# Fixed places for the PSUM stages of a Mamba block's schedule, and the three later taps of a chunk in one run

## What was changed

The loop that shifts stages is gone. Every stage of the shared bank and every borrowed one gets its steps, its reader and, if it borrows, its bank by hand. In detail: z 1 of batch 0 moves ahead of the first scan, in the place of thirteen warming transposes, and z 2 moves from a borrowed bank to the shared one; the normalising of x for batch 1 moves from ScalarE to GpSimd ahead of the first scan; xt of later batches moves some six scans earlier; `in`, `z`, `xp`, `dt`, `o` and `yt` get new positions, some with their steps apart; dt\*u of chunks 1 to 3 is multiplied on GpSimd and transposed one pass ahead of its use and no longer all at the end of the batch before; both silu episodes of a batch move by 3.6 to 5.2 scans (batch 0: the second alone, by 4). The three taps that follow a chunk's first stand 0.01 positions apart, so that no scan lies between them, where they stood 0.7 apart.

```diff
--- before.py
+++ after.py
@@ -199,25 +199,28 @@
                 put(pos + pace * step, "pe", kind, j, b, step)
 
 
-
-        waiting = []
-
-        def put_shared(pos, kind, j, b, lag, reader="act", pace=0.8):
-            waiting.append((pos, len(waiting), kind, j, b, lag, reader, pace))
-
-
         borrowed = {}
 
         lent = {}
 
-        def put_borrowed(pos, kind, j, b, lag, bank, pace=0.8):
-
-            q, unit = int(pos // PASS), pos % PASS
-            s = 1 if bank < 4 else 2 if unit < 8 else 4
-            borrowed[kind, j, b] = (bank, q * PASS + (12 if s == 1 else 2 if s == 2 else 8))
-            lent.setdefault((q + 1 if s == 1 else q, s), []).append((kind, j, b))
-            put_stage(pos, kind, j, b, pace)
-            put(pos + lag, "act", kind, j, b)
+        def put_at(kind, j, b, steps, read, reader="act", bank=None):
+
+
+            if bank is not None:
+                q, unit = int(steps[0] // PASS), steps[0] % PASS
+                s = 1 if bank < 4 else 2 if unit < 8 else 4
+                borrowed[kind, j, b] = (bank, q * PASS + (12 if s == 1 else 2 if s == 2 else 8))
+                lent.setdefault((q + 1 if s == 1 else q, s), []).append((kind, j, b))
+            for step, pos in enumerate(steps):
+                put(pos, "pe", kind, j, b, step)
+            put(read, reader, kind, j, b)
+            if kind == "in":
+                for delay in range(1, TAPS):
+                    put(read + 0.9 + 0.01 * delay, "dve", "tap", j, b, delay)
+            elif kind == "o":
+                put(read + 0.5, "sp", "o", j, b)
+            elif kind == "xp":
+                put(read + 0.1, "sp", "xp", j, b)
 
         def first_prologue():
             put(-99, "act", "exp_table")
@@ -245,11 +248,11 @@
             put(-90.3, "act", "ada", 1, 0)
             put(-87.1, "pe", "ada_t", 1, 0)
             put(-86.5, "dve", "ada_gate")
-            put(-87.05, "pe", "warm", 4)
-            put(-86.9, "pe", "warm", 9)
             put(-84.2, "pe", "warm", 2)
             put_stage(-88, "z", 0, 0, 0.1)
             put(-89.41, "act", "z", 0, 0)
+            put_stage(-87.05, "z", 1, 0, 0.1)
+            put(-85.8, "act", "z", 1, 0)
             for c, pos in enumerate((-90, -89, -87.2, -87)):
                 put(pos, "pe", "xp", 0, 0, c)
             put(-86, "dve", "xp", 0, 0)
@@ -272,10 +275,12 @@
                 put((-83.9, -83.7)[s] if s < 2 else 2 * (s - 2) - 0.3, "dve", "diag", s, 0)
             for c in range(1, C):
                 put(5.5 + 2 * c, "pool", "dtu", c, 0)
-                put_shared(PASS * c - 6.7, "du", c, 0, 1.2)
-            put_shared(1.1, "z", 1, 0, 1.9)
-            put_borrowed(2.1, "z", 2, 0, 2.3, 4)
-            put_shared(3.5, "z", 3, 0, 1.9)
+                if c == 1:
+                    put_at("du", c, 0, [9.3], 10.5)
+                else:
+                    put_at("du", c, 0, [PASS * c - 7.1], PASS * c - 5.9, bank=5)
+            put_at("z", 2, 0, [1.1, 1.9], 3.2)
+            put_at("z", 3, 0, [4.4, 5.2], 7.1)
 
         def prologue(front, b):
             first = b == 1
@@ -284,45 +289,64 @@
                 put(-86.6, "dve", "stats", 0, b)
                 put(-86.55, "dve", "mean", 0, b)
                 put(-85, "pool", "rstd", 0, b)
-                put(-64, "act", "xh", 0, b)
+                put(-84.9, "pool", "xh", 0, b)
             else:
                 for k in range(KT):
-                    put(front - 15 + 2 * k + 0.5, "dve", "stats", k, b)
-                put(front - 7.5, "dve", "mean", 0, b)
-                put(front - 7, "pool", "rstd", 0, b)
-                put(front - 2.5, "act", "xh", 0, b)
+                    put(front - 18 + 2 * k + 0.5, "dve", "stats", k, b)
+                put(front - 10.5, "dve", "mean", 0, b)
+                put(front - 10, "pool", "rstd", 0, b)
+                put(front - 6.5, "act", "xh", 0, b)
             for i in range(DC):
-                put_borrowed(front + (8.1 if first else 2.1) + 0.6 * i, "xt", i, b, 1.5, 4 + i)
+                pos = front + (8.1 if first else -3.8) + 0.6 * i
+                put_at("xt", i, b, [pos], pos + 1.5, bank=(4 if first else 2) + i)
             if b + 1 < BATCHES:
-                put(front + (9.5 if first else 3.5), "sp", "load_x", b + 1)
+                put(front + (9.5 if first else -2), "sp", "load_x", b + 1)
+
+            def at_front(kind, j, steps, read, bank=None):
+                put_at(kind, j, b, [front + pos for pos in steps], front + read, bank=bank)
+
+            if first:
+                in_at = (10.6, 11.6), (16.6, 18.4), (22.9, 25.6), (31, 32.6)
+            else:
+                in_at = (2.3, 3.3), (9.6, 10.7), (18.3, 19.3), (25.6, 26.7)
             for c in range(C):
-                put_shared(front + (9.9 if first else 4.6) + 4.4 * c, "in", c, b, 2.1, pace=0.9)
-            late = front + (35.1 if first else 30.1)
-            put_shared(late, "xp", 0, b, 4.4, pace=1)
-            put_shared(late + 6, "bct", 0, b, 1.2)
-            put(late + 7.4, "sp", "scatter", 0, b)
-            for c in range(C):
-                if first:
-                    pos, bank = front + (44.1, 50.1)[c // 2], (2, 4)[c // 2] + c % 2
-                else:
-                    pos, bank = front + (40.1, 44.1)[c // 2], (4, 2)[c // 2] + c % 2
-                put_borrowed(pos, "dt", c, b, 1.6 + c % 2, bank)
-            soft = front + (53.2 if first else 47.6)
+                at_front("in", c, in_at[c], in_at[c][1] + 1.2)
+            if first:
+                at_front("z", 0, (12.2, 13.2), 14.8, 2)
+                at_front("z", 1, (28.2, 29.2), 30.8, 2)
+                at_front("z", 2, (46.4, 47.4), 48.8)
+            else:
+                at_front("z", 0, (12.2, 13), 14.4, 2)
+                at_front("z", 1, (14.4, 15.2), 16.3, 3)
+                at_front("z", 2, (28.2, 29.2), 30.8, 2)
+            if first:
+                at_front("xp", 0, (38.4, 39.5, 41, 42), 43.2)
+            else:
+                at_front("xp", 0, (37.2, 38.6, 39.6, 41), 42.2)
+            at_front("bct", 0, (44.4,), 45.6)
+            put(front + 46, "sp", "scatter", 0, b)
+            at_front("dt", 0, (44.9,), 46.5, 2)
+            at_front("dt", 1, (44.9,), 47.5, 3)
+            if first:
+                at_front("z", 3, (51.3, 52.3), 53.3)
+            else:
+                at_front("z", 3, (46.4, 47.4), 48.8)
+            at_front("dt", 2, (50.3,), 51.9, 4)
+            at_front("dt", 3, (50.3,), 52.9, 5)
+            soft = front + 53.4
             put(soft, "act", "softplus_table")
             put(soft + 0.1, "act", "softplus", 0, b)
             put(soft + 0.2, "act", "exp_table")
-            for c in range(C):
-                put(soft + 2 + 1.7 * c, "pool", "dtu", c, b)
-                put_shared(soft + 4 + 1.7 * c, "du", c, b, 1.2)
-            put_borrowed(front + 12.1, "z", 0, b, 2.6, 2, pace=1)
-            put_borrowed(front + 28.1, "z", 1, b, 2.6, 2, pace=1)
-            put_shared(front + (43.1 if first else 47.1), "z", 2, b, 2.6, pace=1)
-            put_borrowed(front + 60.1, "z", 3, b, 2.6, 2, pace=1)
+            put(soft + 2, "pool", "dtu", 0, b)
+            at_front("du", 0, (59.4,), 60.4)
+            for c in range(1, C):
+                put(front + U + PASS * c - 11, "pool", "dtu", c, b)
+                at_front("du", c, (U + PASS * c - 7.1,), U + PASS * c - 5.9, 5)
             for s in range(SETS):
                 put(front + (48, 48.1, 50, 52, 55, 57)[s], "sp", "diag", s, b)
 
         def silu_at(b):
-            return b * U + (15 if b == 0 else 13 if b + 1 < BATCHES else 12)
+            return b * U + (15 if b == 0 else 16.6 if b + 1 < BATCHES else 12)
 
         def silu(b):
             pos = silu_at(b) + 0.02
@@ -330,14 +354,18 @@
             put(pos + 0.1, "act", "silu_z", 0, b)
             put(pos + 0.2, "act", "exp_table")
             if b + 1 < BATCHES:
-                pos = b * U + (31.5 if b == 0 else 26)
+                pos = b * U + (35.5 if b == 0 else 31.2)
                 put(pos, "act", "silu_table")
                 put(pos + 0.3, "act", "silu_u", 0, b + 1)
                 put(pos + 0.4, "act", "exp_table")
 
         def epilogue(front, b):
+            if b + 2 < BATCHES:
+                steps = (31, 32.8, 34.3, 35.3), (51.3, 52.3, 54.9, 57.4)
+            else:
+                steps = (10, 11.1, 12.9, 14.9), (31, 32.8, 34.3, 35.3)
             for i in range(DC):
-                put_shared(front + (25.5, 42.1)[i], "o", i, b, 4.8, "dve", pace=1.1)
+                put_at("o", i, b, [front + pos for pos in steps[i]], front + steps[i][-1] + 1.3, "dve")
 
         first_prologue()
         for b in range(BATCHES):
@@ -354,12 +382,13 @@
         for b in range(BATCHES):
             for c in range(C):
                 q = b * C + c
-                put(q * PASS - (8 if b > 0 else 3) if q > 0 else -4, "act", "skip", c, b)
+                put(q * PASS - 2.5 if q > 0 else -4, "act", "skip", c, b)
```

(38 more changed lines are left out.)

## What the kernel has to compute

```python
ada = jnp.einsum('bc,ec->be', jax.nn.silu(c), ada_w) + ada_b
shift, scale, gate = jnp.split(ada, 3, axis=1)
xn = _layernorm(x, ln_g, ln_b)
xn = xn * (1.0 + scale[:, None, :]) + shift[:, None, :]
# the Mamba layer
xz = jnp.einsum('bsd,ed->bse', xn, in_proj_w)
x_in, z = jnp.split(xz, 2, axis=-1)
xt = jnp.transpose(x_in, (0, 2, 1))
u = conv(xt, conv_w, 4 taps, causal, one filter for each channel) + conv_b[None, :, None]
u = jax.nn.silu(jnp.transpose(u, (0, 2, 1)))
x_dbl = jnp.einsum('bsd,ed->bse', u, x_proj_w)
dt_r, B, C = jnp.split(x_dbl, [DT_RANK, DT_RANK + N], axis=-1)      # 64, 16, 16
dt = jax.nn.softplus(jnp.einsum('bsr,dr->bsd', dt_r, dt_proj_w) + dt_proj_b)
A = -jnp.exp(A_log)
# for every step t
h = h * jnp.exp(dt_t[:, :, None] * A) + (dt_t * u_t)[:, :, None] * B_t[:, None, :]
y = jnp.einsum('bdn,bn->bd', h, C_t)
# after the scan
y = y + u * D_param
y = y * jax.nn.silu(z)
x_ssm = jnp.einsum('bsd,ed->bse', y, out_proj_w)
out = x + gate[:, None, :] * x_ssm
```

## The kernel as it stood

| | us |
|---|---|
| median of 3 runs | 440.67 |
| lowest and highest | 438.86 and 440.91 |
| profiled execution, own time | 440.3 |
| its span | 438.2 |
| TensorE matmul busy | 391.3 (89%) |
| VectorE busy | 354.3 (81%) |
| GpSimd busy | 323.9 (74%) |
| ScalarE busy | 305.3 (70%) |
| 256 scans on VectorE, busy time (mean of one 1.20) | 297.4 |
| 127 products by C on GpSimd, busy time (mean of one 2.38) | 298.3 |

### One profiled run, no edit

One profiled execution on the slowest core, in us unless ns is written; L12 is line 12 of the kernel. 1 busy time (PEld: TensorE's weight loads), 2 busy tenths in 40 slices (PEclk: granted clock), 3 DMA queues, 4 the chain that ended last, 5 costly groups with the idle time before them and its releaser, 6 DMA issues.

```text
span 438.2 us, 9081 instructions
## 1 busy us (share of the span) xinstructions
PE 391.3 (89%) x3652; PEld 282.4 (64%) x3652; DVE 354.3 (81%) x385; ACT 305.3 (70%) x437; POOL 323.9 (74%) x165
## 2 busy tenths in 40 slices
PE   8997598789998989799997999889998988989895
PEld 5543375557676766566676875666767777677773
DVE  3469287889788798978878799887878899898992
ACT  3458878468789769597695869587787779656520
POOL 2014395668879988667779988686969999999880
PEclk9999899899999999999998999999999999999999
DMA  8509510000145420000137510000118710000201
GB/s 275 193 3 327 202 50 0 1 0 2 8 145 193 168 75 1 1 1 27 4 122 238 194 50 2 1 1 24 8 32 258 257 57 1 1 25 1 73 1 48
DMA packets 25768, 33.70 MB, mean 77 GB/s; under 512 B 12800, under 2 KB 15616, under 8 KB 25728
## 3 DMA queue, kind: packets, MB, share of 16 engines
q1 hardware_dynamic: 25728, 33.13, 23.6%
HBM read 29.22 MB, written 3.90 MB: 76 GB/s over the span
## 4 chain that ended last, share of the span: by engine, by line
PE 31%; DVE 9%; POOL 9%; issue 8%; ACT 5%; POOLq 0%; DVEq 0%
PE y_ps L769 11%; POOL prod L589 7%; DVE h L1011 7%; PE work_ps L706 5%; PE dbu_two L757 4%; PE dbu_four L757 4%; POOL dtu L491 2%; ACT d_a L906 2%; PE work_ps L675 2%; DVE u L968 1%; PE dbu_four L670 1%; PE work_ps L666 1%; PE work_ps L701 1%; ACT sz L824 1%; DVE sz L1027 1%
## 5 line engine op out<-in xcount | busy, mean ns | idle before, releaser
L589 POOL TENSOR_TENSOR prod<-h,c_rep 128x1024 f32<-128x1024 f32 x127 | 298.3, 2376 | 73.6 <-DVE h L1011 72.6
L906 ACT ACTIVATE d_a<-dt,a_neg 128x512 f32<-128x512 f32 x256 | 177.3, 721 | 60.1 <-DVE h L1011 59.7
L1011 DVE TENSOR_TENSOR_SCAN h<-d_a,dbu_four 128x512 f32<-128x512 f32 x160 | 184.7, 1200 | 16.5 <-PE dbu_four L757 13.4
L769 PE MATMUL y_ps<-ident,prod 128*128 128x128 f32 x1024 | 136.5, 278 | 0.0
L1011 DVE TENSOR_TENSOR_SCAN h<-d_a,dbu_two 128x512 f32<-128x512 f32 x96 | 112.7, 1202 | 24.5 <-PE dbu_two L757 21.6
L769 PEld LDWEIGHTS y_ps<-ident,prod 128*128 128x128 f32 x1024 | 115.0, 142 | 26.7 <-issue 17.8
L757 PEld LDWEIGHTS dbu_two<-diag,dtu_rows 64*128 64x128 f32 x768 | 47.7, 190 | 26.4 <-issue 21.3
L757 PEld LDWEIGHTS dbu_four<-diag,dtu_rows 32*128 32x128 f32 (+1 forms) x1280 | 47.0, 186 | 27.1 <-issue 16.5
L757 PE MATMUL dbu_two<-diag,dtu_rows 64*128 64x128 f32 x768 | 56.8, 288 | 6.5 <-ACT sz L860 3.4
L757 PE MATMUL dbu_four<-diag,dtu_rows 32*128 32x128 f32 (+1 forms) x1280 | 56.1, 283 | 5.6 <-DVE h L1011 5.6
L666 PE MATMUL work_ps<-xn,w_x 128*128 128x512 f32 x48 | 25.4, 635 | 9.5 <-DVE u L968 7.3
(11 more groups left out here) (129 smaller groups left out, 318.6 us busy)
## 6 DMA issues: line engine op xcount, KB each, us to landing
c_rep<-c_dram SPq DMA_DIRECT2D x32, 512.0 KB, 4.8
diag<-diag_dram SPq DMA_DIRECT2D x24, 128.0 KB, 3.8
x_sb<-in_x_rows SPq DMA_DIRECT2D x4, 512.0 KB, 3.6
xt_sb<-in_x_cols SPq DMA_DIRECT2D x4, 512.0 KB, 4.2
out_cols<-xt_sb SPq DMA_DIRECT2D x8, 256.0 KB, 2.1
diag<-in_ada_w SPq DMA_DIRECT2D x3, 512.0 KB, 6.6
diag<-diag_dram SPq DMA_DIRECT2D x24, 64.0 KB, 2.4
diag_dram<-diag SPq DMA_DIRECT2D x8, 128.0 KB, 6.5
```

Of the source, the lines that this page charges most:

```text
L589: nc.gpsimd.tensor_tensor(prod[:, g % RP].rearrange("p n t -> p (n t)"), h[:, g % RH].rearrange("p n t -> p (n t)"), c_rep[:, j, :], ALU.m ...
L769: op = nc.tensor.matmul(y_ps[:, k * P:(k + 1) * P], lhsT=prod[:, g % RP, n, k * P:(k + 1) * P], rhs=ident[:], is_transpose=True, start=Fal ...
L906: nc.scalar.activation(d_a[:, i % RA, :], dt[:, q % RT, :], ACT.Exp, scale=a_neg[:, a_col:a_col + 1]).then_inc(da_ready, 1)
L1011: nc.vector.tensor_tensor_scan(h[:, g % RH, n, :], d_a[:, i % RA, :], dbu, 0.0, ALU.mult, ALU.add).then_inc(scan_done, 1)
```

## Measured

The kernel now needs 1.4% more time.

The changed kernel took 446.73 us (443.77 to 449.37, 4 runs) against 440.62 us before: a ratio of 1.0145, interval 1.0076 to 1.0214. It is slower.

What follows compares the result with a forecast made beforehand. TensorE was taken as closest to its limit, with only idle time to win. 440.7 - 5 (batch 0) + 0.5 (extra z copy) - 5 (middle batches) - 0.7 (last batch) = 430.5, rounded to 431 us, range 424 to 440.

Steps and rivals of the forecast that it cites:

- The three taps in one run only reorder 2.2 us on VectorE and release the work bank earlier; 0.: VectorE's convolution taps, three in one run: only their order and an earlier bank release change, worth 0 us.
- way to end slower: Late readers hold TensorE's queue, tap runs delay scans 2.2 us; 2.6 us lost in each of three batches: 444, chance 0.09.
- The gain in batch 0, 5 us.: Third pair of scans, 8.55 us wait for a set product behind table loads: 3 to 4 us stay, 5 won.
- The gain in the middle batches, 5 us.: Spreading output, projection and dt*u work wins back a third to half of TensorE's idle: about 2.5 us a batch.
- The last batch, 0.5 to 1 us won.: Last batch: earlier sums and output steps win 0.5 to 1 us, entered in the sum as 0.7.

## Review

### Why the prediction was wrong

It forecast 431 us, range 424 to 440, with 0.82 on faster; the kernel took 446.7, and 447.2 in a second timing.

**The main cause.** The three later taps of a chunk's convolution, in one run at the places that the change gives them, stand one scan ahead of VectorE's gate in four passes of the middle batches. The gate is the product that reads a pass's sum out of its bank. TensorE needs it to begin its next sums, and VectorE first waits for ScalarE's copy of a projection that TensorE has just made. TensorE then stood some 3.05 us twice and some 3.78 us twice, and its clock fell to half behind the two longer waits. Moving these four runs one position later, with TensorE's order untouched, took the kernel from 446.7 to 435.0 us, and the middle nine passes from 226.2 to 216.2. Of these 10 us, some 3.4 are clock (an estimate: half of 6.8 us less at half clock) and some 6.6 are the waits themselves. These 10 us are more than the whole slowdown of 6.1 us. The span grew from 438.2 us to 447.5 and 442.1 in two profiles of the changed kernel; 3.8 us of that lie in these nine passes in both, and what differs between the two lies mostly in the last batch's clock.

**"The three taps in one run only reorder 2.2 us on VectorE and release the work bank earlier; 0."** This is the step that failed. VectorE's busy time is unchanged, but what counts is which instruction of another engine stands behind the run. With the taps apart at the same places the kernel took 437.5 us, 9.2 less. The prediction had named the run, beside late readers of banks, in its way to end slower, at 444 us, and then given it nothing in the sum and 0.09 in the chances. Nor is a run bad as such: put into the kernel before, it cost 1.3 us (441.85 against 440.52); there, wherever it came next to a gate, it stood behind it, and TensorE waited for the gate 1.8 us in sum instead of 16.9.

**The gain in batch 0, 5 us.** The mechanism was right: the wait of 8.55 us behind the table loads went, as forecast, and the first pass became shorter by 4.8 us in the slower of the two profiles of the changed kernel and 6.4 in the other. But the next two passes became longer by 1.7 and 3.2 us (27.3 and 27.6, from 25.7 and 24.4). There too a run of taps waits for its projection, and TensorE stands 3.89 and 3.58 us for scans behind it; it was at half clock for 13.7 to 17.1 us of this batch. The run is not the whole reason: with the taps apart in the same places these two waits were still 2.02 and 3.32 us. With transposes of zeros put into the gaps and the order kept, the stretch from the first scan to the third gate fell from 94.8 to 95.9 us to 88.8, 7 below the kernel before. So the gain was given back mostly to the clock behind the gaps.

**The gain in the middle batches, 5 us.** It is there, in the places: with the four runs moved behind the gate the middle nine passes take 216.2 us against 222.4 before, both with 3.4 us at half clock, so 6.2 won. In the change itself the run of taps took more than that back: 226.2, a loss of 3.8.

**The last batch, 0.5 to 1 us won.** A miss of sign: it takes 77.9 us against 76.9 without any fall of the clock, and no run shows why. With 6.8 us at half clock it takes 81.2.

**The clock was left out.** The prediction took every matmul at its mean. A page of the Trainium skill, "TensorE: Matmul & The Clock Gate", section "What's actually happening", says that the slow state is the default and activity releases it, and that the number of slow matmuls at a kernel's start differs from run to run. The traces agree with the first and show a like spread in the middle of a kernel: a clock of 0.57 in the 4 us behind a wait of 3.78 us, and two executions of one kernel at 442.1 and 447.5 us whose last batches differ by 3.3 us. What stays open is why a gap leads to a fall in one execution and not in the next: in one profile none came after 3.04 us idle from 156.2, while the clock fell at 403 behind gaps of 1.09 and 0.61 us.

### What to carry to other kernels

When operations on an in-order engine are packed together, ask which instruction of another engine waits for the first thing behind the pack, and whether the pack itself has to wait for its input; a pack right behind a hand-over (a gate, a bank released) can be free where one position earlier it costs more than all that the rest of a change wins. Read TensorE's granted clock next to its gaps: here a gap was often paid for twice, and transposes of zeros in it won 6 to 7 us in batch 0, but nothing in the middle batches, where as much time at half clock was left. If one change moves places and also the spacing of a group, time the two apart.

### What the runs showed of the hardware

- A gap can cost once more behind its end. In one order, 16 sums took 3.55 us or 1.91, and the last batch 81.2 us or 77.9. One kernel so took 443.8 to 449.4 us, at mean clocks of 0.973 and 0.962, where the kernel before had 438.6 to 441.7 over all timings.
- Transposes of zeros held the clock up in batch 0. The Trainium skill, "TensorE: Matmul & The Clock Gate", "Part 4: PE-mode transpose", says of one kernel that its full clock does not engage for transposes. Here the measurement decides against it as a rule: with 24 transposes of zeros in the gap at the end of the second pass, the four `xp` products behind it took 1.96 us instead of 3.73, and the granted clock was 1.00 there. The kernel's own sums are transposes too, and 16 of them took 1.91 us at full clock.
- VectorE's taps took 2.3 us for three in a run, and 0.72 to 0.75 us each apart: packing them saved nothing on VectorE.
